# One projection product per chunk: value sums evicted by head, and step lists ordered anew

## What was changed

`z` becomes three evictions for each value-sum group: `z g h` copies, of head h's columns, that head's own 32 channels into `z_sb`, which now holds 96 x 448 per chunk. The list of ScalarE has heads 0 and 1, that of VectorE has head 2. The projection is one product with `wp`, the whole 96 x 96 matrix, in place of three with `ph`. The factor that the evictions applied (`v_back`) goes into `wp` when it is built, with the factor 0.5. GpSimd no longer clears `ph`. All four lists are ordered anew; their cut shows the stretch around the first value sums.

```diff
--- PE_STEPS, from the first value sum
-spin 5 seam; vs 0; vs 1; vs 2; vs 3; vs 4; pt 10 0; vs 5; proj 0; pt 11 0; pt 10 1; vs 6;
-vs 7; proj 1; pt 11 1; vs 8; vs 9; tt 0; vs 10; tt 1; vs 11; proj 2; vs 12; vs 13; gt 0; vs 14; proj 3;
+spin 6 seam; spin 3 seam; pt 8 0; pt 8 1; pt 9 0; pt 9 1; spin 3 seam; lt 11; vs 0; vs 1; vs 2; vs 3; vs 4;
+pt 10 0; proj 0; pt 10 1; vs 5; pt 11 0; vs 6; vs 7; proj 1; vs 8; pt 11 1; vs 9; tt 0; vs 11; vs 10;
...
--- ACT_STEPS
-th 0; z 12; z 14; z 13; zx 0; th 1; zx 1; z 16; z 15; z 17; z 18; z 20; z 19; th 2; th 3; zx 2; th 4; zx 3;
+z 10 0; z 12 0; z 11 0; z 12 1; th 0; z 13 0; z 14 0; z 13 1; z 14 1; zx 0; z 15 1; th 1; z 16 1; z 15 0;
...
--- DVE_STEPS
-exw 11 1; exw 11 0; al 10 0; res 0; al 10 1; al 11 0; res 1; al 11 1; st 0; ag 0; tok 0; res 2; st 1; ag 1;
+exw 11 0; al 10 0; z 4 2; z 5 2; res 0; z 6 2; al 10 1; z 7 2; exw 11 1; al 11 0; al 11 1; z 9 2; res 1;
...
@@ -396,6 +400,30 @@
                 e.wait_ge(ev_ok, V["ev", h, "l3"])
             else:
                 e.wait_ge(ev_ok, max(V["ev", h, op] for op in (("c", "d") if k == MTWO else ("a", "b"))))
+
+        def heads_taken(e, *groups):
+
+            for ok, done in ((zs_ok, A), (zd_ok, V)):
+                last = [done["z", zg, h] for zg in groups for h in range(NH) if ("z", zg, h) in done]
+                if last:
+                    e.wait_ge(ok, max(last))
+
+        def z_ready(e, zg):
+
+            t = zg // ZG
+            e.wait_ge(z_mm, P["vs", zg])
+            if t >= 2:
+                e.wait_ge(proj_ok, P["proj", t - 2])
+            else:
+                e.wait_ge(conv_ok, product_done(*PRODUCTS[-1]))
+
+        def head_part(zg, h):
+
+            t, sub = divmod(zg, ZG)
+            b0, b1 = ZSUB[sub]
+            r = slice(h * HD, (h + 1) * HD)
+            bank = z_ps[zg % 2][r, 0:(b1 - b0) * NH * T * T].rearrange("p (b h n) -> p b h n", h=NH, n=T * T)
+            return z_sb[r, t % 2, b0 * T * T:b1 * T * T].rearrange("p (b n) -> p b n", n=T * T), bank[:, :, h, :]
 
         def low_ready(e, h, k):
 
@@ -587,8 +615,6 @@
                     ins = e.memset(s_ring.rearrange("p k (y c) -> p k y c", c=KH)[:, :, 0:WIN + 2:WIN + 1, :], 0.0)
                 elif name == "last":
                     ins = e.memset(bass.AP(pl, INF * PN + TILES - 1, [[NP * PN, 128], [TILES, ROWP]]), 0.0)
-                elif name == "ph":
-                    ins = e.memset(ph[:, :, :], 0.0)
                 elif name == "exw":
                     ins = e.memset(exw[:, :, :], 0.0)
                 elif name == "identb":
@@ -874,7 +900,7 @@
                 late = t * CB + b1 > HB
                 e.wait_ge(al_ok, max(V["al", g, vy] for g in range(UNITS) for vy in range(2) if late or unit(g)[0] == 0))
                 if zg >= 2:
-                    e.wait_ge(zs_ok, A["z", zg - 2])
+                    heads_taken(e, zg - 2)
                 elif zg == 1:
                     conv_released(e, *PRODUCTS[-3])
                 v = ring[t % RING][0:NQ, :, :].rearrange("p b c -> p (b c)")
@@ -888,17 +914,13 @@
                 last.then_inc(z_mm, 1)
 
             def project(t):
-                e.wait_ge(zs_ok, max(A["z", ZG * t + n] for n in range(ZG)))
+                heads_taken(e, *range(ZG * t, ZG * (t + 1)))
                 if t:
                     e.wait_ge(x1_ok, V["res", t - 1])
                 else:
                     conv_released(e, *PRODUCTS[-1])
                     e.wait_ge(prep_ok, A["prep", 0])
-                zv = z_sb[:, t % 2, :].rearrange("p (b n) -> p b n", b=CB)
-                for h in range(NH):
-                    last = e.matmul(proj_ps[0:C, 0:CP], ph[:, h, :], zv[:, :, h * T * T:(h + 1) * T * T],
-                                    start=(h == 0), stop=(h == NH - 1))
-                last.then_inc(proj_ok, 1)
+                e.matmul(proj_ps[0:C, 0:CP], wp[:, :], z_sb[:, t % 2, :], start=True, stop=True).then_inc(proj_ok, 1)
 
             def tokens_turn(t):
                 e.wait_ge(x1_ok, V["res", t])
@@ -951,7 +973,7 @@
                     e.matmul(attn_ps[0][:, 0:FF * 128], w1t[:, 0:128], w1t[:, :], start=True, stop=True)
 
             def warm(count):
-                e.wait_ge(zs_ok, A["z", ZG * NCH - 1])
+                heads_taken(e, ZG * NCH - 1)
                 for n in range(count):
                     e.matmul(warm_ps[:, 0:FF * 128], w1t[:, 0:128], w1t[:, :], start=True, stop=True)
 
@@ -1093,10 +1115,8 @@
                 e.wait_ge(prep_pe, P["prep", p])
                 b = prep_ps
                 if p == 0:
-                    e.wait_ge(const_ok, G["const", "ph"])
-                    for h in range(NH):
-                        r = slice(h * HD, (h + 1) * HD)
-                        ins = scaled(ph[r, h, :], b[r, 0:C], 0.5)
+                    e.wait_ge(vsc_ok, 3)
+                    ins = scaled(wp[:, :], b[0:C, 0:C], sc[0:C, v_back:v_back + 1])
                 elif p == 1:
                     ins = copy(wqt[:, :], b[0:C, 0:CA])
                 elif p < 2 + FF:
@@ -1133,17 +1153,9 @@
                 e.wait_ge(pt_ok, P["pt", g, vy])
                 copy(probs_v(ah, g, vy), probs_ps(g, vy)).then_inc(ah_ok, 1)
 
-            def z_taken(zg):
-                t, sub = divmod(zg, ZG)
-                e.wait_ge(z_mm, P["vs", zg])
-                e.wait_ge(vsc_ok, 2)
-                if t >= 2:
-                    e.wait_ge(proj_ok, P["proj", t - 2])
-                else:
-                    e.wait_ge(conv_ok, product_done(*PRODUCTS[-1]))
-                b0, b1 = ZSUB[sub]
-                n0, n1 = b0 * NH * T * T, b1 * NH * T * T
-                scaled(z_sb[:, t % 2, n0:n1], z_ps[zg % 2][0:C, 0:n1 - n0], sc[0:C, v_back:v_back + 1]).then_inc(zs_ok, 1)
+            def z_taken(zg, h):
+                z_ready(e, zg)
+                copy(*head_part(zg, h)).then_inc(zs_ok, 1)
 
             def tokens_high(t):
                 e.wait_ge(tok_ok, V["tok", t])
@@ -1518,6 +1530,13 @@
                 e.wait_ge(vsc_ok, 1)
                 e.tensor_scalar(expo(v_back)[0:C, :], expo(v_scale)[0:C, :], EXPONENT, None, ALU.bitwise_xor).then_inc(vsc_ok, 1)
 
+                e.wait_ge(vsc_ok, 2)
+                e.tensor_scalar(sc[0:C, v_back:v_back + 1], sc[0:C, v_back:v_back + 1], 0.5, None, ALU.mult).then_inc(vsc_ok, 1)
+
+            def z_taken(zg, h):
+                z_ready(e, zg)
+                e.tensor_copy(*head_part(zg, h)).then_inc(zd_ok, 1)
+
             def v_low(p):
                 e.wait_ge(v_hi, A["vhi", p])
                 e.tensor_tensor(split_part(p, 1), image_part(p), split_part(p, 0), ALU.subtract).then_inc(v_lo, 1)
@@ -1624,7 +1643,7 @@
             run(DVE_ORDER, {"fill": fill, "ones": image_ones, "bs": stats, "ag0": gathered, "gn": group, "xn": normalised, "sc": q_scales,
                             "zs": z_scales, "comb": combine, "low": weights_low, "xf": transform, "bias": bias,
                             "quant": quantise, "ql": ql, "ev": evict, "mx": maximum, "sub": subtracted, "sm": summed,
-                            "rs": inverse, "exw": weighted, "al": probs_low, "vpow": v_powers, "vback": v_backs,
+                            "rs": inverse, "exw": weighted, "al": probs_low, "z": z_taken, "vpow": v_powers, "vback": v_backs,
                             "vlo": v_low, "res": residual, "st": token_stats, "ag": token_moments, "tok": tokens,
                             "gs": gram_taken, "chain": chain, "t1": attended, "ss": squares_sum, "q8": tokens8,
                             "relu": relu, "h8": hidden8, "yb": y_bias})
```

More of the change, by code:

```diff
@@ L86 @@
 PE_STEPS = """
[L87 to L106, removed]
@@ L112 @@
[L112 to L116, removed]
@@ L117 @@
-out 3; warm 1; hid 5 2; warm 2; warm 1; out 4; xqt 6; hid 6 0; hid 6 2; hid 6 1; out 5; out 6;
+spin 4 begin; spin 3 begin; spin 1 begin; spin 4 begin; spin 3 begin; spin 4 begin; spin 2 begin; wqk 0;
+wqk 1; mean; sums; var; qsum; spin 2 early; spin 2 early; spin 1 early; spin 2 early; raw 0 0;
+spin 1 early; spin 1 early; spin 1 early; raw 0 1; raw 0 2; wsum; spin 1 early; spin 1 early; spin 2 early;
+spin 1 early; spin 3 early; spin 2 early; vt; raw 0 3; w 0 0; val 1; val 0; val 3; w 0 1; val 2; raw 1 0;
@@ new lines @@
+w 1 0; val 5; w 1 1; c 0 0 0 lh; c 0 0 0 hh; c 0 0 1 hl; c 0 0 1 lh; c 0 0 1 hh; c 0 0 0 hl; c 0 1 1 hh;
+c 0 1 1 lh; c 0 1 1 hl; w 2 1; w 2 0; val 4; spin 1 next 2; c 0 1 0 hh; c 0 1 0 lh; c 0 1 0 hl; c 0 2 0 hh;
+c 0 2 1 hh; raw 1 1; spin 3 next 3; c 0 2 0 lh; w 3 1; c 0 2 1 hl; prep 0; w 3 0; spin 1 next 4;
+c 0 2 1 lh; c 0 2 0 hl; c 0 3 0 hh; val 6; c 0 3 1 hh; raw 1 2; w 4 1; w 4 0; raw 1 3; c 0 3 1 hl;
+c 0 3 0 lh; c 0 3 1 lh; w 5 0; prep 1; c 0 3 0 hl; c 0 4 1 hh; c 0 4 0 hh; c 0 4 0 lh; c 0 4 0 hl; prep 2;
@@ new lines @@
+c 0 4 1 lh; c 0 4 1 hl; w 5 1; c 0 5 0 hh; w 6 0; prep 3; c 0 5 1 hh; c 0 5 0 hl; c 0 5 0 lh; c 0 5 1 lh;
+c 0 5 1 hl; c 0 6 0 hh; c 0 6 0 hl; c 0 6 0 lh; c 1 0 0 hh; c 1 0 1 lh; c 1 0 0 hl; c 1 0 1 hh; c 1 0 0 lh;
```

(67 more changed lines are left out.)

50 lines of the change are left out of this document (21 added, 29 removed).

## The computation

```python
# layer 0
qkv = einsum('oc,bchw->bohw', w_qkv, gn(x)) + b_qkv
attn = softmax(conv7x7(concat(q * scale, k)) + b_dm + bias_table, axis=window)    # 49 weights per head and pixel
out = sum(vw * attn, axis=window).reshape(B, 96, H, W)      # vw: v of the 49 neighbours; head h has channels 32h to 32h+31
x = x + einsum('oc,bchw->bohw', w_proj, out) + b_proj
# layer 1: tokens, a linear attention without softmax, then a quantised FFN (96 -> 384 -> 96)
t = t + attn1(ln(t)); t = t + ffn(ln(t))
```

## Where the time went without the edit

| | before |
|---|---|
| time, median of 3 runs | 247.89 us (246.73 to 248.39) |
| the profiled execution's own time | 246.05 us |
| its span on the slowest core (core 7) | 244.1 us |
| spans of the other cores | 238.9 to 240.9 us |
| PE busy | 220.5 us (90%) |
| DVE busy | 188.6 us (77%) |
| ACT busy | 111.4 us (46%) |
| POOL busy | 71.8 us (29%) |
| chain that ended last | PE 51%, DVE 24%, issue 10%, ACT 5%, DMA 5% |

### Profiler output for the unedited kernel

How to read it: one execution, slowest core, us unless ns; L and a number is a source line. 1 busy time by engine, 2 the same in 40 slices (tenths; PEclk the granted TensorE clock), 3 DMA queues, 4 the chain that set the end, 5 groups by cost and what they waited for, 6 DMA issues and landing times.

```text
span 244.1 us, 5162 instructions; the slowest of 8 cores (238.9 to 244.1 us)
## 1 busy us (share of the span) xinstructions
PE 220.5 (90%) x1859; PEld 145.0 (59%) x1859; DVE 188.6 (77%) x423; ACT 111.4 (46%) x213; POOL 71.8 (29%) x101
## 2 busy tenths in 40 slices
...
GB/s 144 221 135 29 0 1 0 3 1 3 0 0 0 87 134 84 161 216 134 200 188 195 198 64 3 136 196 27 3 1 5 0 3 0 0 0 45 43 57 57
DMA packets 28134, 16.93 MB, mean 69 GB/s; under 512 B 25646, under 2 KB 26889, under 8 KB 28061
## 3 DMA queue, kind: packets, MB, share of 16 engines
...
## 4 chain that ended last, share of the span: by engine, by line
PE 51%; DVE 24%; issue 10%; ACT 5%; DMA 5%; SPq 2%; POOL 1%; POOLq 0%; DVEq 0%; ACTq 0%
PE bank L810 20%; PE bank L899 7%; PE bank L886 7%; DMA al<-in_L_conv_w_dm 5%; PE bank L866 3%; DVE lg L1280 2%; DVE wcl L1302 2%; DVE pl L1306 2%; PE bank L790 2%; ACT h L1011 2%; DVE ah L1296 2%; PE bank L972 2%; DVE rx L1306 1%; PE bank L930 1%; PE bank L921 1%
## 5 line engine op out<-in xcount | busy, mean ns | idle before, releaser
L646 POOL TENSOR_TENSOR qkl<-pl,qkh 128x465 f16<-128x465 f32 x18 | 24.4, 1370 | 81.0 <-ACT qkh L1011 81.0
L810 PE MATMUL bank<-qkl,wch 128*98 128x419 f16 x156 | 33.4, 343 | 1.0 <-POOL qkl L646 1.0
L810 PE MATMUL bank<-qkh,wch 128*98 128x419 f16 x156 | 33.5, 342 | 0.0
L810 PE MATMUL bank<-qkh,wcl 128*98 128x419 f16 x156 | 33.0, 342 | 0.0
L810 PEld LDWEIGHTS bank<-qkh,wch 128*98 128x98 f16 x156 | 18.6, 124 | 9.5 <-issue 1.5
L810 PEld LDWEIGHTS bank<-qkl,wch 128*98 128x98 f16 x156 | 18.3, 124 | 9.7 <-issue 2.3
L810 PEld LDWEIGHTS bank<-qkh,wcl 128*98 128x98 f16 x156 | 18.9, 124 | 8.7 <-issue 0.8
L1011 ACT ACTIVATE qkh<-pl 128x465 f16<-128x465 f32 x21 | 12.3, 588 | 20.3 <-DVE pl L1306 20.3
L1011 ACT ACTIVATE ah<-bank 100x392 f16<-100x392 f32 x24 | 11.3, 494 | 19.3 <-PE bank L866 19.2
L1014 ACT ACTIVATE z_sb<-bank,sc 96x432 f32<-96x432 f32 (+1 forms) x21 | 12.8, 629 | 15.1 <-PE bank L886 15.0
L899 PE MATMUL bank<-z_sb,ph 96*96 96x448 f32 x42 | 19.4, 602 | 0.0
...
## 6 DMA issues: line engine op xcount, KB each, us to landing
...
```

Of the source, the lines that this page charges most:

```text
L646: e.tensor_tensor(qkl[:, k, :], pl[:, k, :], qkh[:, k, :], ALU.subtract).then_inc(qk_log, 1)
L810: last = e.matmul(conv_out(h, k), wt[:, weight(k, part), y * 2 * NO:(y + 1) * 2 * NO], rhs, start=(FIRST_TERM[h, k] == step and y == 0), s ...
```

## Measured

Change in run time: +2.1%.

The changed kernel takes 252.76 us (median of 4 runs, 251.9 to 253.27); the kernel before took 248.14 us beside it (4 runs). The ratio is 1.021, with a 95% interval of 1.017 to 1.026: **slower by about 2%**, where 3% faster was forecast.

The account below looks back on a forecast made before the run. The prediction took TensorE to bound the kernel between 150 and 196 us. From 247.9 us it took 11 for removed projection products and added 2.5 for new waits, 239.4; it predicted 239.5 us, range 236 to 244.5.

Parts of the forecast that it names:

- That TensorE bounds the stage and that the projection stood whole in its chain: Value stage, 150 to 196 us: TensorE bounds it, and every projection, 2.3 us a chunk, stands whole in the chain.
- The sum, 10.8 us removed and 2 to 3 us lost to new waits: Whole kernel: 247.9 - 11 + 2.5 = 239.4 us, from projection products removed and new waits between engines.
- VectorE, forecast at about 4 us of a chunk's 4.3: Value stage: TensorE needs about 4.3 us a chunk, VectorE about 4 us, so the bound nearly moves to VectorE.
- The eviction: Value-sum evictions: one of a third of the columns should take an estimated 0.36 us.
- At full clock: Seven projections, 18.3 us in the chain, 16.2 at full clock: 10.8 us removed, up to 12.8 without the low clock.
- In the new orders of the convolution I see nothing of size: Convolution's reordered lists: no effect of size seen, but they could cost or bring 2 us.
- The strongest way to the other side: VectorE holds TensorE up 1.5 us a chunk, reordered convolution loses 2 us: 249 us; chance of slower 0.06.

## Afterwards

### Why the prediction was wrong

**The main cause.** TensorE's clock fell to 0.5 (1.2 GHz) after idle stretches that the change made or lengthened, at two places. In the value stage (150 to 190 us) it did so on all eight cores, for 17 to 20 us, behind a stall of 1.9 to 2.7 us. With the last two loads of values left out, stall and fall were gone, and the median core fell from 243.4 to 235.0 us, the time from 252.8 to 245.0 us; the kernel before gained 0.8 and 2.8 us by the same. (The median core is taken over all cores of all executions.) Near 24 us the new lists let TensorE idle on one to four cores, which then had 17 us at 0.5 and ended 7 to 8 us behind. With what TensorE's late step waits for moved ahead in the lists, that fall was on no core of the profiled execution, 1 core in 80 instead of 10 in 40 lay over 4.5 us above the median core, and the time was 248.5 us. With both done it was 240.15 us. That is near the 239.5 us that had been forecast, but it doesn't bear the forecast out: two loads are left out, and the kernel before without them took 243.8 us, so that the change is worth 1.5% there and not 3%.

**That TensorE bounds the stage and that the projection stood whole in its chain:** right for the kernel before. On a core whose clock did not fall, TensorE had 37.0 of the 37.9 us from the first value sum to the last projection's end (150.9 to 188.8).

**The sum, 10.8 us removed and 2 to 3 us lost to new waits:** the removed products were sized rightly, the new waits too low. With the loads left out of both kernels and the clock at 1.00, the same stretch took 37.9 us before and 31.6 us (150.0 to 181.6) in the changed kernel, 6.3 us less and not 8. So some 4.5 us of the 10.8 went to new waits, an estimate from the difference of the two. Over the whole kernel the median core was then 4.3 us faster (239.3 to 235.0), its quiet cores, those without a fall, some 5 to 6 us. VectorE, forecast at about 4 us of a chunk's 4.3, had 3.9 of 4.4 us, and from 165 us on it was the largest part of the chain of waits (8.1 of 15 us). In the changed kernel as it stands VectorE has no part in the stage's chain on core 5: TensorE has 35.5 of 40.5 us there, at clock 0.5 for 20.5 of them. The eviction was overestimated, 0.28 us on ScalarE against 0.36.

**"At full clock", the step that failed.** The prediction took the low clock for a thing of the kernel before that might go, and let it only add to the gain. It was a thing that less work on TensorE brings on. The kernel before was at the edge: the same stall was there at 0 to 1.4 us, and one of its two cores at 1.37 us lost its clock. The removed products were what TensorE did while a block of its instructions was on its way. Beside the loads the packet landed 10.2 to 13.2 us after the first value sum before and 10.4 to 11.0 us now, and TensorE needed it after 13.3 us before and after 9.7 to 9.9 us now. So the first 3 us gained turned into a stall, and the stall cost the clock: 27 matmuls of a value sum then took 1.20 us instead of 0.74, and one projection 1.61 instead of 0.75.

That the loads cause the stall is shown by leaving them out. That it is the instruction packet that waits behind them is argued from landing times: without the loads it came 7.6 to 8.1 us after the first value sum, ahead of the need; in the kernel before only the five cores whose packet came after 12.7 us or more stalled; and TensorE went on 1.4 to 1.7 us after each late packet. No run moved the packet alone. The Trainium skill (Runtime: NRT & Kernel Launch, Instruction fetch mechanics) says that the sequencer fetches its instructions in 16 KiB blocks over a DMA queue of its own, at a cost that is mostly hidden. The packets of 16,384 bytes here agree; "mostly hidden" does not hold beside loads that fill the DMA engines, where the stall was 0.8 to 2.7 us. Of the clock, the Trainium skill (TensorE: Matmul & The Clock Gate, What's actually happening) says that the chip passes a share of the clock pulses by how busy TensorE has lately been. The falls here agree: in the changed kernel's profiled execution each of the ten between 20 and 200 us began during idle time of 1.1 to 2.7 us or within 3 us of its end.

**"In the new orders of the convolution I see nothing of size":** wrong. Feeding the transpose of the value weights (`vt`) earlier took the kernel from 4.6 to 2.0 us above the kernel before that was run beside it. The page before showed VectorE nearly full from about 18 us on, and the full lists showed `vpow`, the step of VectorE that `vt` waits for, moving behind other work. What hid it was that most cores lose nothing there. A core loses when the weights land late for the time at which TensorE is through with its spins, the matmuls that only keep it busy; and the time is that of the slowest core of eight.

**The strongest way to the other side,** 249 us, by VectorE's holding TensorE up by 1.5 us a chunk and the new convolution order losing 2 us, had the right sign and for its greater part the wrong mechanism. The waits between the engines came to some 0.65 us a chunk, the same estimate over seven chunks; the new order did lose time, by the clock of a few cores, and the clock did the rest.

**What stays open:** the price of the code change alone, since the one run of the new code with the lists of before (255.3 us) put its evictions behind other work; and the short falls near 30 us, which the kernel before has as well (four cores with 3.4 to 6.8 us when its late loads were left out).
